# One transformer layer on eight cores: feed-forward units split on VectorE, values two phases behind, K and V in eighths

## The edit

Five things are changed.

1. **Units are split on VectorE.** `hidden` and `output` become a first part (the one instruction that empties the bank) and a rest. The first part is issued in the phase after the unit's end; the rest follows at once except in phases 0 to 3 of a pair, where it is held until phase 4 or until a second unit has ended. `evacuate` moves from phase 1 to phase 2 and stands ahead of the unit.
2. **Values lag two phases.** `values` takes one tile `j`. In phases 0 and 1 the previous pair's last four tiles are done; phase 2 has one tile and then the transposes, phase 3 three. The first tile waits for both halves of `evacuate`. `NE` goes from 4 to 8, and the scratch of GpSimd's DMA is set to 4096 bytes.
3. **The schedule of feed-forward matmuls and banks.** `aux_plan` deals the transposes' bank after phase 2's matmuls, and `ffn_schedule` counts phase 2 as holding 0.5 and phase 3 as 1.2 matmuls already, and the phases of the sums 2.1 each; in other phases half of a phase's matmuls go ahead of its first values instead of one.
4. **The two sums of the second norm** stand in phases 8 and 9 instead of both in 8, and VectorE's `ln2_stats` in phase 10 instead of 9.
5. **K and V move in eighths**, 256 KB each. In slice 0 the stores stand two at a time behind each weight piece; the loads for the next pair are issued one every third phase from phase 1 (K) and from phase 3 (V).

```diff
-NE = 4
+NE = 8
...
+    busy = [1.2 if i == 3 else 0.5 if i == 2 else 0 for _ in range(NPAIR) for i in range(NPH)]
+    for s in range(1, NS):
+        for i in (8, 9):
+            busy[s * NP * NPH + i] = 2.1
...
-            for i, x in enumerate(part):
-                at[lo + a + i * (b - a) // len(part)].append(x)
+            each = (len(part) + sum(busy[lo + a:lo + b])) / (b - a)
+            room, i = 0.0, 0
+            for g in range(lo + a, lo + b):
+                room += each - busy[g]
+                while i < len(part) and i < room - 0.001:
+                    at[g].append(part[i])
+                    i += 1
+            at[lo + b - 1] += part[i:]
     return at
...
-    i = g % NPH
-    if i in (0, 1):
-        return []
-    return [x for q in ([g - 1] if i > 2 else [g - 3, g - 2, g - 1]) for x in units_ending(q)]
...
-    def store_k(p):
+    def store_k(p, c):
+        part = slice(c * T // 8, (c + 1) * T // 8)
+        if c == 0 and p == 0:
             sp.wait_ge(S["kcent"], 2)
+        elif c == 0:
             sp.wait_ge(S["kev"], 8 * p)
-        sp.dma_start(out=t["Kd"][p], in_=t["kb"][p % 2]).then_inc(S[f"s_k{p % 2}"], 16)
-    def store_v(p):
-        sp.dma_start(out=t["Vd"][p], in_=t["vres"][p]).then_inc(S[f"s_v{p % 2}"], 16)
-    def load_k(n):
-        sp.dma_start(out=t["kb"][n % 2], in_=t["Kd"][n % NP]).then_inc(S[f"l_k{n % 2}"], 16)
-    def load_v(n):
-        sp.dma_start(out=t["vb"][(n + 1) % 2], in_=t["Vd"][n % NP]).then_inc(S[f"l_v{(n + 1) % 2}"], 16)
+        sp.dma_start(out=t["Kd"][p][:, part], in_=t["kb"][p % 2][:, part]).then_inc(S[f"s_k{p % 2}"], 16)
+    def store_v(p, c):
+        part = v_part(c)
+        sp.dma_start(out=t["Vd"][p][:, part], in_=t["vres"][p][:, part]).then_inc(S[f"s_v{p % 2}"], 16)
+    def v_part(c):
+        return slice(c * 8 * VC + 2 if c else 0, (c + 1) * 8 * VC + 2)
+    def load_k(n, c):
+        p = n % NP
+        if c == 0:
+            if n < 2 * NP:
+                sp.wait_ge(S[f"s_k{p % 2}"], 128 * (p // 2 + 1))
+            sp.wait_ge(S["qk"], (n - 1) * NKT)
+        part = slice(c * T // 8, (c + 1) * T // 8)
+        sp.dma_start(out=t["kb"][n % 2][:, part], in_=t["Kd"][p][:, part]).then_inc(S[f"l_k{n % 2}"], 16)
+    def load_v(n, c):
+        if c == 0:
+            if n == NP:
+                sp.wait_ge(S["s_v0"], 128 * 4)
+                sp.wait_ge(S["s_v1"], 128 * 3)
+            sp.wait_ge(S["av"], (n - 1) * NPH)
+        part = v_part(c)
+        sp.dma_start(out=t["vb"][(n + 1) % 2][:, part], in_=t["Vd"][n % NP][:, part]
+                     ).then_inc(S[f"l_v{(n + 1) % 2}"], 16)
...
-                store_k(p)
-                if p < 7:
-                    store_v(p)
                 if p == 1:
-                    sp.wait_ge(S["s_v0"], 16)
+                    sp.wait_ge(S["s_v0"], 128)
                     sp.wait_ge(S["av"], NPH)
-                    sp.dma_start(out=t["vb"][0], in_=t["Vd"][7]).then_inc(S["l_v0"], 16)
-            if n + 1 == NP:
-                load_k(NP)
-                load_v(NP)
+                    for c in range(8):
+                        sp.dma_start(out=t["vb"][0][:, v_part(c)], in_=t["Vd"][7][:, v_part(c)]
+                                     ).then_inc(S["l_v0"], 16)
...
-                for j in range(p * 8 + 2, min(p * 8 + 10, 64)):
-                    load_wpiece(j)
+                for c in range(8):
+                    if p * 8 + c + 2 < 64:
+                        load_wpiece(p * 8 + c + 2)
+                    for d in (2 * c, 2 * c + 1):
+                        if d < 8:
+                            store_k(p, d)
+                        elif p < 7:
+                            store_v(p, d - 8)
+                    if p == 7:
+                        load_k(NP, c)
+                        load_v(NP, c)
                 continue
...
-                if n + 1 < NPAIR and i == 1 and p:
-                    load_k(n + 1)
-                if n + 1 < NPAIR and i == 12:
-                    load_v(n + 1)
+                if n + 1 < NPAIR and i % 3 != 2 and i < 25:
+                    sp.wait_ge(S["qk"], n * NKT + 2 * i)
+                    if i % 3 == 1:
+                        load_k(n + 1, i // 3)
+                    elif i:
+                        load_v(n + 1, i // 3 - 1)
...
-    def hidden(fs, u):
+    def hidden_first(fs, u):
+        a = AUX[fs, u]
+        h = t["ta"][u % 2]
+        v.wait_ge(S["ffn"], fs * NU + u + 1)
+        v.tensor_scalar(h, t["aux"][BANK[fs, u]], t["b1q"][:, u:u + 1], 0.0, ALU.add, ALU.max
+                        ).then_inc(S["auxev"], 1)
+    def hidden_rest(fs, u):
         a = AUX[fs, u]
         b = u % 2
         h, y, z = t["ta"][b], t["tb"][b], t["tc"][b]
-        v.wait_ge(S["ffn"], fs * NU + u + 1)
         v.wait_ge(S["auxev"], a + 1)
         done(own(v.scalar_tensor_tensor(z, h, R11_K, h, ALU.mult, ALU.add)))
         done(own(v.scalar_tensor_tensor(h, h, -R11_K, z, ALU.mult, ALU.add)))
...
         round4_of(h, h, t["hq"][:, u * SW:(u + 1) * SW], y, z).then_inc(S["hq"], 1)
         v.wait_ge(S["hq"], fs * NU1 + u + 1)
...
+    def output_first(fs, u):
         late = fs == NS - 2 and u >= NU2 - LATE
         bank = t["late"][u % 2] if late else t["aux"][BANK[fs, NU1 + u]]
+        q = t["ta"][u % 2]
         v.wait_ge(S["ffn"], fs * NU + NU1 + u + 1)
         first = v.tensor_scalar(q, bank, t["b2q"][:, u:u + 1], None, ALU.add)
         if late:
             done(own(first))
         else:
             first.then_inc(S["auxev"], 1)
+    def output_rest(fs, u):
...
+    held = []
     for s in range(NS):
         for p in range(NP):
             n = s * NP + p
             for i in range(NPH):
+                if n and i == 2:
+                    evacuate(n - 1)
                 if s:
-                    for fs, u in ffn_units_after(n * NPH + i):
-                        if u < NU1:
-                            hidden(fs, u)
-                        else:
-                            output(fs, u - NU1)
-                if n and i == 1:
-                    evacuate(n - 1)
-                if n and i == ATT_PH + 1:
+                    for x in ffn_units_after(n * NPH + i):
+                        unit_first(*x)
+                        held.append(x)
+                    while len(held) > 1 or (held and i > 3):
+                        unit_rest(*held.pop(0))
+                if n and i == 3:
                     residual(n - 1)
                 if n < 7 and i % 4 == 0 and i:
                     keys(n * 8 + i // 4 - 1)
...
                     keys(n * 8 - 1)
                 if s == 0 and i in W_PHASES:
                     wpiece(p * 8 + W_PHASES.index(i))
-                if s and p == 0 and i == 9:
+                if s and p == 0 and i == 10:
                     ln2_stats(s - 1)
                 if s and p == 0 and i == 12:
                     ln2(s - 1)
+    for x in held:
+        unit_rest(*x)
...
-    def values(n, i, which=(0, 1)):
+    def values(n, j):
         vb = t["vres"][n] if n < 7 else t["vb"][(n + 1) % 2]
-        te.wait_ge(S["exp"], n * NKT + 2 * i + which[-1] + 1)
-        if i == 0:
+        te.wait_ge(S["exp"], n * NKT + j + 1)
+        if j == 0:
             if n >= 7:
-                te.wait_ge(S[f"l_v{(n + 1) % 2}"], 16 * ((n - 7) // 2 + 1))
-        for kt in [2 * i + w for w in which]:
-        if which[-1]:
+                te.wait_ge(S[f"l_v{(n + 1) % 2}"], 128 * ((n - 7) // 2 + 1))
+            if n:
+                te.wait_ge(S["ev_nv"], 2 * n)
+        e = t["e"][(n * NKT + j) % NE]
+        for h in range(2):
+            for q in range(4):
+                ins = te.matmul(t["nv"][h][:, q, :], e[:, h * SW + q * 128:h * SW + (q + 1) * 128],
+                                vb[:, 1 + j * VC + h * HD:1 + j * VC + (h + 1) * HD],
+                                start=(j == 0 and q == 0), stop=(j == NKT - 1 and q == 3))
+        if j % 2:
             ins.then_inc(S["av"], 1)
...
-    def ln2_sums(s):
+    def ln2_sum(s, x):
+        if x == 0:
+            te.wait_ge(S["acc"], 2 * (s + 1) * NP)
+        aux_free(BEFORE["sum", s, x])
+        ins = te.matmul(t["aux"][BANK["sum", s, x]], t["onesf"], t["accq" if x else "accs"], start=True, stop=True)
+        if x:
+            ins.then_inc(S["lnsum"], 1)
...
-            if n and i == ATT_PH:
-                att_transposes(n - 1)
-            if s and p == 0 and i == 8:
-                ln2_sums(s - 1)
             work = FFN_AT[n * NPH + i]
-            for fs, u, k in work[:1]:
+            first = len(work) if i == 2 else 0 if i == 3 else (len(work) + 1) // 2
+            for fs, u, k in work[:first]:
                 ffn(fs, u, k)
-            if i > 1:
-                values(n, i - 1, (0,))
-            elif n and i == 0:
-                values(n - 1, NPH - 1, (0,))
+            if s and p == 0 and i in (8, 9):
+                ln2_sum(s - 1, i - 8)
+            if i > 3:
+                values(n, 2 * i - 4)
+            elif i == 3:
```

(23 more changed lines are left out.)

65 lines of the change are left out of this document (26 added, 39 removed).

## What the kernel has to compute

```python
x = x + attn(layernorm(x))          # 16 heads of 64, K = Q = values, K centred over tokens
x = x + ffn(layernorm(x))
# attn:
x_centered = xh - jnp.mean(xh, axis=1, keepdims=True)
corr = softmax(einsum('bthd,bThd->bhtT', x_centered, x_centered))
out  = einsum('bhtT,bThd->bthd', corr, xh)
# ffn (H = 4096), q(v, e, m) rounds v to m mantissa bits:
h = relu(q(einsum('bsd,hd->bsh', q(x,4,3), q(w1,4,3)) + q(b1,4,3), 5, 10))
y = q(einsum('bsh,dh->bsd', q(h,4,3), q(w2,4,3)) + q(b2,4,3), 5, 10)
out = where(bernoulli(key(42), 0.8), y / 0.8, 0)
```

## Where the time went without the edit

| | |
|---|---|
| median of 3 runs | 2259.21 us (2257.26 to 2317.64) |
| the profiled execution | 2261.43 us |
| its slowest core, 6: span | 2259.9 us (cores 2250.7 to 2259.9) |
| TensorE matmul busy | 1992.3 us, 88% |
| ScalarE busy | 2022.1 us, 89% |
| VectorE busy | 1169.9 us, 52% |
| GpSimd busy | 215.9 us, 10% |
| front, before the first exponential | 134.0 us |
| exponentials, first to last start | 134.0 to 2075.5 us |

### One profiled run, no edit

One profiled execution on the slowest core, in us unless ns is written; L12 is line 12 of the kernel. 1 busy time (PEld: TensorE's weight loads), 2 busy tenths in 40 slices (PEclk: granted clock), 3 DMA queues, 4 the chain that ended last, 5 costly groups with the idle time before them and its releaser, 6 DMA issues.

```text
span 2259.9 us, 63800 instructions; the slowest of 8 cores (2250.7 to 2259.9 us)
## 1 busy us (share of the span) xinstructions
PE 1992.3 (88%) x23700; PEld 1079.4 (48%) x23700; DVE 1169.9 (52%) x1665; ACT 2022.1 (89%) x2253; POOL 215.9 (10%) x257
## 2 busy tenths in 40 slices
PE   1258888888889999999999999999999899999776
PEld 1235455555445555555555555555554455555333
DVE  5756777777655655111376653111654453113872
ACT  3479899999999999999999999999998899997641
POOL 3410111111100000000000000000000000000000
PEclk9999999999999999999999999999999999999888
DMA  8957555655533333233433332333333322412333
GB/s 269 319 174 225 184 180 185 178 180 183 192 122 119 119 119 109 102 133 133 146 115 104 106 114 91 133 124 108 131 126 109 112 99 102 132 58 67 112 126 112
DMA packets 62166, 313.54 MB, mean 139 GB/s; under 512 B 8112, under 2 KB 12208, under 8 KB 47536
## 3 DMA queue, kind: packets, MB, share of 16 engines
q1 hardware_dynamic: 53424, 282.16, 38.6%
q0 software_dynamic: 8448, 27.30, 3.0%
HBM read 250.45 MB, written 58.99 MB: 137 GB/s over the span
## 4 chain that ended last, share of the span: by engine, by line
ACT 42%; PE 33%; DVE 9%; issue 8%; DMA 6%; ACTq 1%; DVEq 0%; SPq 0%; POOL 0%; POOLq 0%
ACT e L683 40%; PE aux L855 11%; PE sc L754 11%; PE nv L790 10%; DMA xb<-x_tok 3%; DMA wl<-w_piece 2%; DVE st L410 1%; ACTq L682 1%; DVE tc L397 1%; ACT vall L663 1%; DVE tz L583 1%; PE aux L819 1%; DMA w1t<-w1q 1%; DVE tb L396 0%; DMA b2q<-b2f 0%
## 5 line engine op out<-in xcount | busy, mean ns | idle before, releaser
L683 ACT ACTIVATE e<-sc 128x1024 bf16<-128x1024 f32 x2048 | 1891.0, 1107 | 50.4 <-PE sc L754 44.4
L754 PE MATMUL sc<-kb 64*128 64x512 bf16 x4096 | 807.9, 383 | 88.8 <-ACT e L683 72.7
L790 PEld LDWEIGHTS nv<-vb,e 128*128 128x128 bf16 x12800 | 538.0, 98 | 285.9 <-issue 202.8
L790 PE MATMUL nv<-vb,e 128*128 128x65 bf16 x12800 | 661.4, 195 | 3.8 <-DVE att L453 2.2
L754 PEld LDWEIGHTS sc<-kb 64*128 64x128 bf16 x4096 | 245.7, 93 | 364.5 <-issue 324.4
L855 PE MATMUL aux<-xq,w1t 128*128 128x512 bf16 x1024 | 356.6, 389 | 29.8 <-DVE resid L466 13.4
L855 PE MATMUL aux<-hq,w2t 128*128 128x512 bf16 x960 | 327.3, 386 | 11.1 <-DMA w2t<-w2q 9.6
L790 PE MATMUL nv<-vall,e 128*128 128x65 bf16 x3584 | 186.4, 195 | 0.3 <-DVE att L453 0.3
L508 DVE TENSOR_SCALAR ta<-aux,b1q 128x512 f32<-128x512 f32 x96 | 71.9, 749 | 218.5 <-PE aux L855 218.5
L527 DVE TENSOR_SCALAR ta<-aux,b2q 128x512 f32<-128x512 f32 x22 | 16.5, 751 | 314.6 <-PE aux L855 314.3
L855 PEld LDWEIGHTS aux<-xq,w1t 128*128 128x128 bf16 x1024 | 98.2, 97 | 151.7 <-issue 127.5
(11 more groups left out here) (98 smaller groups left out, 1198.8 us busy)
## 6 DMA issues: line engine op xcount, KB each, us to landing
vb<-Vd SPq DMA_DIRECT2D x25, 2080.5 KB, 10.4
kb<-Kd SPq DMA_DIRECT2D x24, 2048.0 KB, 9.4
xb<-x_tok SPq DMA_DIRECT2D x16, 2048.0 KB, 11.3
wl<-w_piece SPq DMA_DIRECT2D x64, 512.0 KB, 4.2
w1t<-w1q SPq DMA_DIRECT2D x128, 256.0 KB, 3.1
w2t<-w2q SPq DMA_DIRECT2D x32, 1024.0 KB, 5.4
Kd<-kb SPq DMA_DIRECT2D x8, 2048.0 KB, 10.6
Vd<-vall SPq DMA_DIRECT2D x7, 2080.5 KB, 16.7
```

Of the source, the lines that this page charges most:

```text
L683: a.activation(t["e"][k % NE], t["sc"][k % 2], AF.Exp, bias=t["shift"], scale=1.0).then_inc(S["exp"], 1)
L754: ins = te.matmul(t["sc"][k % 2][:, h * SW:(h + 1) * SW], kb[rows, kt * 128:(kt + 1) * 128], kb[rows, s * SW:(s + 1) * SW], start=True, st ...
L790: ins = te.matmul(t["nv"][h][:, q, :], e[:, h * SW + q * 128:h * SW + (q + 1) * 128], vb[:, 1 + kt * VC + h * HD:1 + kt * VC + (h + 1) * H ...
```

## A guess before measuring

ScalarE's exponentials, one per 0.917 us, were taken as the bound, with 64.5 us over that pace; terms summing to 36.5 us took the profiled 2261.43 to 2224.9, then 2222.5 after a 2.2 offset from the median; range 2209 to 2242.

## Measured

Run time went down by 1.6%.

The changed kernel took 2222.16 us (the profiled execution) and 2220.4 us; the kernel before, beside it, 2256.33 to 2259.21 us. The ratio is 0.9839, with a 95% interval of 0.9811 to 0.9868: 1.6% less, resolved as a gain and inside the 2% that count as "same".

A forecast was written before the change was run, and what follows sets the result against it.

The forecast's parts named there:

- stores in eighths, pairs 0 and 1: Slice 0: weight pieces no longer queue behind large stores, so ScalarE's gaps of 5.50 and 5.28 go; 10.8 us gained.
- rest held back, pairs 26 and 27: With the rest behind `residual`, the gaps of 5.30 and 5.96 and the slow exponentials after them go; 14.3 us gained.
- milder six: Heads 11, 12, 17, 20, 25 and 28 have a milder wait of 0.6 us each, which goes; 3.6 us gained.
- new waits: In pairs 9, 17, 25 and 26 TensorE's transposes wait 0.5 to 0.6 us for their bank; 2.4 us lost.
- ordinary: Heads of 24 pairs: spreading values and transposes over phases 1 to 3 returns 0.45 of 0.96 us each; 10.8 us gained.
- heads of slice 0: Seven heads without feed-forward matmuls, where the same values and transposes stand: 0.2 us each, 1.4 us gained.
- three-matmul phases: Phases with three feed-forward matmuls rise from 20 to 47, 0.13 us each for 27; 3.5 us lost.
- sums apart: The second norm's two sums, put in separate phases, delay scores less: 0.5 us three times, 1.5 us gained.
- tail (scratch and the rest of "at 0"): Loads in eighths, GpSimd's scratch and the deeper ring were priced at 0; the tail was to stay at 184 us.
- late bank in four heads: Pairs 9, 17, 25 and 26: the transposes' bank is emptied behind `evacuate`, TensorE waits 0.5 to 0.6 us; 2.4 us lost.
- first rival: Heads give nothing and values wait about 0.6 us for `evacuate` in every later head; 2247 us, chance 0.10.
- The third: Eighths don't overlap on SyncE's queue, holding up twelve pairs with hidden units by 14.8 us each; 2400 us, chance 0.04.

The follow-up runs named there:

- a_whole: The changed kernel with K and V stores and loads whole again, in the order and with the waits of the kernel before: 2227.31 us.
- b_eighths: The kernel before with only K and V in eighths, stores behind the weight pieces: 2250.47 us.
- a_spread: The changed kernel with half waits for `evacuate`, transposes between phase 3's scores, values 1 to 5 over phases 3 and 4, feed-forward matmuls moved to phase 2: 2212.74 us.
- a_flat: The changed kernel with the extra weights of phases 2 and 3 taken out of the feed-forward plan, and phase 8's weight too: 2225.29 us.
- b_hold: The kernel before with only units split, the rest held in phases 0 to 3 and `evacuate` ahead of the unit: 2249.13 us.

## Afterwards

### Why the prediction was right and where it was wrong

The time, 2222.5, came out within half a microsecond of the profiled run, but the sum behind it did not: its 36.5 us were to lie in the exponentials' stretch, and the stretch gave 27.9 in the median core (30.6 from slowest to slowest). The tail, priced at nothing, gave 10.6. Two misses of opposite sign met, so the closeness of the total is luck.

```text
step                                            predicted  measured
stores in eighths, pairs 0 and 1                   10.8       7.3
rest held back, pairs 26 and 27                    14.3      15.2
other heads: milder six, new waits, ordinary    3.6-2.4+10.8   8.0
heads of slice 0                                    1.4      -2.1
three-matmul phases                                -3.5      -1.9
sums apart                                          1.5       1.2
tail (scratch and the rest of "at 0")               0        10.6
```

The 10.8 is for 24 heads, two of which (0.9) stand in the row of pairs 26 and 27.

- **"Loads in eighths, GpSimd's scratch, `NE` 8 ... All of these at 0" failed** for the scratch. The setting is worth 9.21 - 0.47 = 8.7 us at the program's end, on every core. The tail gave 1.9 more, which is less than cores of one run differ by (172.1 to 177.5 here) and isn't settled. "Front and tail stay at 134 and 184" failed with it. The deeper ring does take a wait away, as the prediction has it, but 0 hides what it is worth: with six slots the wait comes back as 33.5 us of idle ScalarE instead of 21.1. It is a condition of step 2 that a sum of separate steps doesn't show. What the lag of two phases is worth by itself no run shows.
- **Stores in eighths: the mechanism held, the size was off by the core.** 10.8 was read on core 6. That core lost 13.0 in pairs 0 and 1 and loses 1.2 now, 11.8 gained; but the other seven had lost only 7.1 to 10.9. A step's price on the slowest core is not its price on the core that is slowest afterwards. `a_whole` and `b_eighths` show the same 6.3 and 7.8.
- **The rest held back: right in size, and only half right in cause.** All 15.2 went. But the new dealing of banks alone brings those pairs to 3.2, so the prediction's account of the earlier trace rows, a unit's rounding ahead of `residual`, is one of two conditions. In the full change holding is worth 9.6 us of the stretch all the same, most of it at pairs 10, 11, 18 and 19, where without it the rounding would stand ahead of `evacuate`. The prediction looked for no such wait.
- **"Of the 0.96 of a pair I give back 0.45 in 24 pairs" was mis-sized.** Phase 1's 0.31 and phase 3's 0.10 went, phase 2 rose from 0.46 to 0.56. The estimate of 0.2 over the pace for eight values and the transposes between two scores was 0.54: the scores are 1.46 apart there. By the starts 0.30 of it is that work, so taking off what overlaps was right and its size a little off, and the other 0.24 is the wait for `evacuate`. That wait the prediction priced in four heads only; the trace has it in 26, with 0.17 us of idle time in most, a small form of its first rival. The reason given for staying near the middle, that the rest of the 0.96 lies inside the pair, was wrong as well: phases 0 to 4 held 0.07 + 0.31 + 0.46 + 0.10 + 0.01 = 0.95 of it.
- **The late bank in four heads, -2.4,** cost less. The row of the waits in the changed kernel is

```profile
PE aux L866 <- DVE ta L531: 1.5, 4, 0.4
```

- **Slice 0's heads got worse, not better.** Their phase 2 rose from 0.27 to 0.60 over two steps, by the same two groups in one place and the same wait; `a_spread` has 0.03 there. The sign was wrong, because the old order kept the transposes and the values apart.
- **Three-matmul phases and the sums** came out near the sum's values: -1.9 against -3.5, with `a_flat` giving 3.4 for their price alone, and 1.2 against 1.5. The sums have no run of their own.
- **What would show it:** the long gaps went; the wait for a weight piece went; no feed-forward matmul waits for `residual`; the step stayed at 0.917. Idle time fell to 21.1 and not 15, and heads are 59.5 apart and not 59.2, in both for the most part by the head's 0.54. The tail did not stay at 184.
- **The rivals.** None took over; of the first, the small form named above came. The third, that eighths don't overlap on SyncE's queue, is answered by K's row of the DMA issues (count, KB each, median us to landing), beside the 9.4 us of the earlier trace rows:

```profile
kb<-Kd SPq DMA_DIRECT2D x192, 256.0 KB, 3.5
...
w1t<-w1q SPq DMA_DIRECT2D x128, 256.0 KB, 3.1
```

Twenty-four such landings in a pair would be 24 x 3.1 = 74 us one after another; pairs take 59.5, so they overlap. The Trainium skill ("DMA: Bandwidth & Descriptors", section "Measured (HBM→SBUF, 128 partitions, SWDGE, issued from GpSimd)") has transfers batched to 1 MiB or more. That did not decide the time here: from `a_whole` to the changed kernel, the pairs that load K and V lose the same, 13.1 and 12.9 at heads and 5.2 and 5.1 inside, and in pairs 0 and 1 small transfers among the weight pieces win 6.3 us.

### What to carry to other kernels

Where one engine sets the pace by a fixed step, add up the other engine's work between two of its deliveries, by starts and not by modelled lengths: each group may be as long as a step, and it is the one place where two groups meet, and a short wait with them, that costs, not their total. When an edit shortens a wait and wins nothing, look whether the next instruction waits for the same thing. Let work that empties a shared bank go ahead of work that only rounds, at every place where a bank changes hands, and deepen a ring together with the lag that needs it. Large stores in a queue ahead of small urgent loads are best cut and interleaved; and price a step on all cores, and the program's last instruction too, before calling either nothing.

### What the runs showed of the hardware

- **GpSimd's closing DRAIN depends on the DMA scratch size:** 9.21 us at the default, 3.41 at 8192 bytes, 0.47 at 4096, equal on all cores and in kernels that otherwise differ. The default's size in bytes is not in these runs. The Trainium skill ("SBUF — State Buffer", section "SBUF size: 192, 224, or 256?") has 16 KiB of each partition reserved for DMA descriptors. With that page's 16384 bytes as the default, a straight line through 0.47 and 9.21 makes 8192 bytes an estimated 3.38 us, against 3.41 measured. That the time is spent on clearing or walking this area is only argued.
- **A TensorE stall with no releaser.** In pair 6 of the changed kernel, phase 18, a value matmul at 524.69 comes after 1.69 us of "issue", and ScalarE has a gap of 1.49 at 525.36; of the eight cores only this one has it so, and another loses 0.6 us there. In `b_hold` six cores lose 1.0 to 2.9 us in the same pair, in phase 7, which is most of what its pairs 2 to 7 lose over the kernel before; there one core has 0.5. Its cause was not tried.
